# Third stage of a four-layer graph network: products of high and low fp32r parts turned into plain float32 products, with another order of all engines

**Profile.** The page is one execution under the profiler, slowest core; times in us unless marked ns, Lnnn a source line. Parts: engine busy times, 40 slices in busy tenths (PEclk is TensorE's granted clock), DMA queues, the critical chain, the costliest instruction groups (busy, mean ns, idle before and its releaser), DMA issues.

```text
span 1153.3 us, 20529 instructions
## 1 busy us (share of the span) xinstructions
PE 1094.6 (95%) x6736; PEld 961.6 (83%) x6736; DVE 941.3 (82%) x2940; ACT 908.7 (79%) x1971; POOL 587.4 (51%) x652
## 2 busy tenths in 40 slices
PE   5999999788999999999999999999999999999866
PEld 3888988676888888888888888888888888888755
DVE  6999833257898988999899998989899988899853
ACT  3888855366888888888888888888888888888753
POOL 2333200125665666665556666666666666665531
PEclk9999999798999999999999999999999999999987
DMA  5666579812111111121111222211111111111000
GB/s 155 217 214 216 194 218 296 249 47 65 47 57 56 56 56 57 56 65 57 57 56 57 64 74 68 65 58 57 56 56 57 56 57 56 57 38 38 10 10 18
DMA packets 70267, 99.17 MB, mean 86 GB/s; under 512 B 6673, under 2 KB 28305, under 8 KB 70161
## 3 DMA queue, kind: packets, MB, share of 16 engines
q1 hardware_dynamic: 70160, 97.87, 26.9%
HBM read 63.76 MB, written 34.08 MB: 85 GB/s over the span
## 4 chain that ended last, share of the span: by engine, by line
PE 86%; DVE 5%; ACT 4%; issue 2%; POOL 2%; DMA 2%; POOLq 0%; SPq 0%; DVEq 0%; ACTq 0%
PE bank L444 26%; PE bank L473 14%; PE bank L461 9%; PE bank L463 9%; PE bank L462 9%; PE bank L450 6%; PE bank L492 2%; PE bank L494 2%; PE bank L562 1%; PE bank L567 1%; PE bank L539 1%; PE bank L605 1%; PE bank L544 1%; PE bank L455 1%; PE bank L609 1%
## 5 line engine op out<-in xcount | busy, mean ns | idle before, releaser
L444 PE MATMUL bank<-weights,silu 128*128 128x128 f32 x1024 | 142.4, 284 | 3.0 <-DVE silu L1258 1.5
L444 PEld LDWEIGHTS bank<-weights,silu 128*128 128x128 f32 x1024 | 130.9, 197 | 10.4 <-DVE silu L1258 2.0
L1407 POOL TENSOR_TENSOR perceptron<-perceptron,rms_wide 128x512 f32<-128x512 f32 x32 | 41.3, 1292 | 163.0 <-ACT perceptron L827 163.0
L1451 POOL TENSOR_TENSOR h_lo<-h,h_hi 128x512 fp32r<-128x512 f32 x32 | 41.0, 1280 | 77.5 <-ACT h_hi L855 77.5
L872 ACT ACTIVATE agg_hi<-bank 128x512 fp32r<-128x512 f32 x32 | 19.1, 598 | 64.2 <-PE bank L444 64.2
L1411 POOL TENSOR_TENSOR h_less_n<-h,candidate 128x512 f32<-128x512 f32 x32 | 42.2, 1318 | 49.1 <-ACT candidate L838 49.0
L461 PE MATMUL bank<-h_hi,weights_hi 128*128 128x512 f32 (+1 forms) x128 | 59.3, 463 | 7.9 <-POOL h_lo L1451 7.4
L1425 POOL TENSOR_TENSOR masked<-masked,adj 128x512 f32<-128x512 f32 x32 | 46.9, 1466 | 38.8 <-ACT masked L863 38.8
L473 PE MATMUL bank<-weights,h_col 128*128 128x256 f32 x256 | 62.3, 387 | 2.1 <-ACT h_col L941 2.1
L473 PE MATMUL bank<-weights,h 128*128 128x256 f32 x256 | 62.6, 389 | 1.6 <-ACT h L906 1.6
L473 PE MATMUL bank<-first_weights,h_first 128*128 128x256 f32 x256 | 60.7, 380 | 0.0
(11 more groups left out here) (262 smaller groups left out, 3995.3 us busy)
## 6 DMA issues: line engine op xcount, KB each, us to landing
adj_rows<-in_adj_rows_dram SPq DMA_DIRECT2D x34, 256.0 KB, 3.7
y_dram<-y_out SPq DMA_DIRECT2D x34, 256.0 KB, 3.3
x_first<-in_x_dram SPq DMA_DIRECT2D x32, 256.0 KB, 2.9
h_dram<-h_first SPq DMA_DIRECT2D x32, 256.0 KB, 2.0
message_dram<-told SPq DMA_DIRECT2D x32, 256.0 KB, 2.0
h<-h_dram SPq DMA_DIRECT2D x32, 256.0 KB, 2.8
y_main<-y_dram SPq DMA_DIRECT2D x32, 256.0 KB, 2.7
adj<-in_adj_dram SPq DMA_DIRECT2D x32, 256.0 KB, 2.7
```

What stands on the lines that cost most here:

```text
L444: last = pe.matmul(out[:, b, :], lhs(b), rhs(b), start=start and b == 0, stop=stop, skip_group_check=True)
L1407: pool.tensor_tensor(hidden[3][:, :, :], hidden[3][:, :, :], rms_wide[:, :, :], ALU.mult).then_inc(scaled_3_ready, 1)
```

**Timings so far.**

| | before |
|---|---|
| median of three runs | 1154.0 us |
| the profiled execution, span of its trace | 1155.09 us, 1153.3 us |
| TensorE matmul busy | 1094.6 us (95%), 6736 records |
| VectorE busy | 941.3 us (82%) |
| ScalarE busy | 908.7 us (79%) |
| GpSimd busy | 587.4 us (51%) |
| chain that ended last, by engine | PE 86%, DVE 5%, ACT 4% |
| HBM read, written | 63.76 MB, 34.08 MB |

**Task.**

```python
# layer 0, h = relu(layernorm(x))
h1 = relu(bn(conv1d(h.T, conv1_w, 0)));  h2 = bn(conv1d(h1, conv2_w, 8))      # 17 taps
x_conv = relu(h2 + h.T).T
s = h @ w_se.T + b_se
A = exp(-(sq[:, :, None] + sq[:, None, :] - 2 * s @ s.T))                      # s has 3 columns
x_nmp = A @ relu(h @ w_msg.T + b_msg)                                           # with adj as mask
gi = concat([x_conv, x_nmp]) @ w_ih.T + b_ih;  gh = h @ w_hh.T + b_hh           # 3 x 128 columns each
r, z = sigmoid(gi_r + gh_r), sigmoid(gi_z + gh_z)
out = (1 - z) * tanh(gi_n + r * gh_n) + z * h
# layer 1
f_hom = norm * (adj @ (norm * (h @ theta)));  gate = sigmoid(h @ W_t + b_t)
out = elu(gate * f_hom + (1 - gate) * (h @ W_h))
# layer 2
h = layernorm(h) * gamma + beta
out = h_in + relu((adj @ h) @ W_rel + b_rel + h @ W_root)
# layer 3
agg = epsilon * h + adj @ h
out = silu(rmsnorm(agg @ W1 + b1) * rms_weight) @ W2 + b2                       # W1 128x512, W2 512x128
```

**Modification.** The parts are gone: no high and low weights, no high and low tiles of `h0`, `nmp`, `x_conv`, `agg` and gram, and none of the operations that made them. Each of the fifteen products is one plain float32 matmul of 512 columns. The steps of the third stage stand in another order on every engine, some at another lag (TensorE has six turns of lag where it had five), with other banks of PSUM and other waits to suit. Stages one and two lose only the making of the split weights.

```diff
-            def parts_product(out, a_hi, a_lo, hi, lo, start, stop):
-                pe.matmul(out, a_hi, hi, start=start, stop=False, skip_group_check=True)
-                pe.matmul(out, a_hi, lo, start=False, stop=False, skip_group_check=True)
-                return pe.matmul(out, a_lo, hi, start=False, stop=stop, skip_group_check=True)
-
-            def split_product(out, name, skip, hi, lo, start=True, stop=True, width=P):
-                part = slice(SPLIT[name] + skip, SPLIT[name] + skip + width)
-                return parts_product(out, weights_hi[:, part], weights_lo[:, part], hi, lo, start, stop)
+            def product(out, name, skip, tile, start=True, stop=True, width=P):
+                part = slice(WIDE[name] + skip, WIDE[name] + skip + width)
+                return pe.matmul(out, weights_wide[:, part], tile, start=start, stop=stop, skip_group_check=True)
...
-                    parts_product(bank[2][:, :, :], gram_hi[:, :], gram_lo[:, :], agg_hi[:, :, :], agg_lo[:, :, :], True, True).then_inc(gram_done, 1)
-                    split_product(bank[0][:, :, :], "W1", 0 * P, agg_hi[:, :, :], agg_lo[:, :, :]).then_inc(hidden_done, 1)
...
+                    product(bank[5][:, :, :], "W1", 0 * P, agg[:, :, :]).then_inc(hidden_done, 1)
...
+                    pe.matmul(bank[1][:, :, :], gram[:, :], agg[:, :, :], start=True, stop=True).then_inc(gram_done, 1)
...
-            turns(turn3, GROUPS, 5)
+            turns(turn3, GROUPS, 6)
...
-                    act.activation(agg_hi[:, :, :], bank[2][:, :, :], ACT.Copy)
-                    act.activation(agg[:, :, :], bank[2][:, :, :], ACT.Copy).then_inc(agg_ready, 1)
+                    act.activation(agg[:, :, :], bank[3][:, :, :], ACT.Copy).then_inc(agg_ready, 1)
...
-                    act.activation(x_conv_hi[:, :, :], conv_sum[:, :, :], ACT.Relu, bias=bn_bias[:, 1:2]).then_inc(x_conv_steps, 1)
...
-                    act.activation(h0_hi[g % 2][:, :, :], h0[g % 3][:, :, :], ACT.Copy).then_inc(h0_hi_ready, 1)
...
-                    act.activation(nmp_hi[:, :, :], bank[4][:, :, :], ACT.Copy).then_inc(nmp_hi_ready, 1)
+                    act.activation(nmp[:, :, :], bank[5][:, :, :], ACT.Copy).then_inc(nmp_ready, 1)
...
-                    dve.tensor_tensor(agg_lo[:, :, :], bank[2][:, :, :], agg_hi[:, :, :].bitcast(F32), ALU.subtract).then_inc(agg_lo_ready, 1)
...
-                    dve.tensor_tensor(nmp_lo[:, :, :], bank[4][:, :, :], nmp_hi[:, :, :].bitcast(F32), ALU.subtract).then_inc(nmp_lo_ready, 1)
...
-                    dve.tensor_tensor(x_conv_lo[:, :, :], conv_sum[:, :, :], x_conv_hi[:, :, :].bitcast(F32), ALU.subtract).then_inc(x_conv_lo_ready, 1)
...
-                    pool.tensor_tensor(h0_lo[g % 2][:, :, :], h0[g % 3][:, :, :], h0_hi[g % 2][:, :, :].bitcast(F32), ALU.subtract).then_inc(h0_lo_ready, 1)
```

More of the change, by code:

```diff
@@ L36 @@
 PER = 4
-PIECES = 4
 GROUPS = GRAPHS // PER
@@ L386, in turn3 @@
             def turn3(t):
-                g = t.back(1)
+                g = t.back(7)
                 if g.real:
[L389 to L404, removed]
+                    sp.wait_ge(result_ready, g.upto())
+                    sp.dma_start(d_out[:, g.n, :, :], result[:, :, :]).then_inc(stored, 16)
                 g = t.back(1)
@@ L426, in turn3 @@
                     sp.dma_start(y_main[g % 2][:, :, :], d_y[0:P, PER * g.n:PER * (g.n + 1), :]).then_inc(y_loaded[g % 2], 16)
[L427 to L432, removed]
+            turns(turn3, GROUPS, 7)
             sp.wait_ge(stored, 16 * GROUPS)
@@ new lines, in turn3 @@
+                g = t.back(2)
+                if g.real:
+                    product(bank[3][:, :, :], "ih", 2 * P, conv_sum[:, :, :], start=False).then_inc(gates_done, 1)
+                g = t.back(6)
+                if g.real:
+                    pe.wait_ge(silu_ready, g.steps(4, 4))
+                    per_graph(bank[0], lambda b: silu[1][:, b, :], lambda b: weight("W2", P, 1 * P), start=False, stop=False).then_inc(out_1_done, 1)
+                g = t.back(3)
+                if g.real:
+                    pe.wait_ge(f_hom_steps, g.steps(2, 2))
+                    per_graph(bank[4], lambda b: adj[g % 4][:, b, :], lambda b: f_hom[:, b, :]).then_inc(hom_done, 1)
@@ L629, in turn3 @@
+                if g.real:
+                    pe.wait_ge(hid_ready, g.steps(1, 4))
+                    product(bank[5][:, :, :], "W1", 2 * P, agg[:, :, :]).then_inc(hidden_done, 1)
+                g = t.back(1)
+                if g.real:
+                    pe.wait_ge(rest_loaded[g % 2], g.transfers(2))
+                    per_graph(bank[1], lambda b: y_rest[g % 2][:, b, :], lambda b: waves_rest[:, :], start=False).then_inc(conv2_done, 1)
                     if g.first: pe.wait_ge(pads_ready, 1)
@@ new lines, in turn3 @@
+                if g.real:
+                    pe.wait_ge(gru_steps, g.steps(2, 2))
+                    if g.past(3): pe.wait_ge(hid_ready, g.steps(3, 4, 3))
+                    turned(bank[5], gru).then_inc(gru_turned, 1)
+                g = t.back(1)
+                if g.real:
+                    product(bank[4][:, :, :], "hh", 0 * P, h0[g % 3][:, :, :], stop=False)
+                g = t.back(5)
+                if g.real:
+                    product(bank[3][:, :, :], "W1", 1 * P, agg[:, :, :]).then_inc(hidden_done, 1)
@@ L1143, in turn3 @@
             def turn3(t):
+                g = t.back(3)
+                if g.real:
+                    for b in range(PER):
+                        last = dve.bn_stats(norm2.stats[:, b, :], x2[:, b, :])
+                    last.then_inc(norm2_moments_steps, 1)
                 g = t.back(2)
                 if g.real:
-                    dve.wait_ge(f_het_steps, g.steps(2, 2))
-                    dve.wait_ge(hom_done, g.upto())
-                    for b in range(PER):
-                        last = dve.scalar_tensor_tensor(out=hom[:, b, :], in0=bank[2][:, b, :], scalar=deg_scale[:, b:b + 1],
-                                                        in1=f_het[:, b, :], op0=ALU.mult, op1=ALU.subtract)
@@ L1156, in turn3 @@
+                    dve.tensor_tensor(x1[:, :, :], bank[5][:, :, :], x_in[g % 3][:, :, :], ALU.add).then_inc(x1_ready, 1)
+                g = t.back(3)
+                if g.real:
+                    dve.wait_ge(norm2_moments_steps, g.steps(1, 2))
+                    dve.sem_inc(dve_held, 1)
+                    for b in range(PER):
+                        last = dve.bn_aggr(norm2.moments[:, b, :], norm2.stats[:, b, :])
+                    last.then_inc(norm2_moments_steps, 1)
                 g = t.back(4)
@@ L1170, in turn3 @@
-                g = t.back(4)
+                    dve.wait_ge(x1_ready, g.upto())
+                    for b in range(PER):
+                        last = dve.bn_stats(norm1.stats[:, b, :], x1[:, b, :])
+                    last.then_inc(norm1_moments_steps, 1)
+                g = t.back(5)
                 if g.real:
@@ L1186, in turn3 @@
-                g = t.back(3)
-                if g.real:
-                    dve.wait_ge(conv_rel_done, g.steps(1, 2))
-                    if g.past(1): dve.wait_ge(x3_b2_ready, g.upto(1))
-                    dve.tensor_tensor(x3[:, 2:4, :], bank[2][:, 1:PER:2, :], row("rel")[:, 2:4, :], ALU.add)
-                    dve.wait_ge(conv_rel_done, g.steps(2, 2))
-                    dve.tensor_tensor(x3[:, 0:2, :], bank[6][:, 1:PER:2, :], row("rel")[:, 0:2, :], ALU.add).then_inc(x3_0_ready, 1)
-                    dve.wait_ge(x3_0_ready, g.upto())
-                    dve.scalar_tensor_tensor(out=x3[:, :, :], in0=x3[:, :, :], scalar=0.0, in1=x2_h2[:, :, :],
-                                             op0=ALU.max, op1=ALU.add).then_inc(x3_ready, 1)
-                    dve.wait_ge(x3_ready, g.upto())
-                    for b in range(PER):
-                        last = dve.bn_stats(norm3.stats[:, b, :], x3[:, b, :])
-                    last.then_inc(norm3_moments_steps, 1)
@@ L1200, in turn3 @@
-                g = t.back(2)
-                if g.real:
-                    dve.wait_ge(elu_exp_ready, g.upto())
-                    dve.scalar_tensor_tensor(out=x2[:, :, :], in0=elu_neg[:, :, :], scalar=-1.0, in1=elu_pos[:, :, :],
-                                             op0=ALU.add, op1=ALU.add).then_inc(x2_ready, 1)
-                g = t.back(3)
-                if g.real:
-                    dve.wait_ge(norm3_moments_steps, g.steps(1, 2))
-                    dve.sem_inc(dve_held, 1)
-                    for b in range(PER):
-                        last = dve.bn_aggr(norm3.moments[:, b, :], norm3.stats[:, b, :])
-                    last.then_inc(norm3_moments_steps, 1)
@@ L1212, in turn3 @@
-                g = t.back(2)
-                if g.real:
-                    dve.wait_ge(x2_ready, g.upto())
-                    for b in range(PER):
-                        last = dve.bn_stats(norm2.stats[:, b, :], x2[:, b, :])
```

(101 more changed lines are left out.)

579 lines of the change are left out of this document (255 added, 324 removed).

**Predicted.** The prediction took TensorE to bound the steady third stage, with VectorE, ScalarE and GpSimd work off the path. Its sum was 1154 + 80 (dearer products) - 2 (net at the stage's ends) = 1232 us, range 1219 to 1247.

**Effect.** Slower: a run takes 4.6% more time than it did.

The changed kernel takes 1205.77 us (median of four runs, 1204.55 to 1207.81) where the kernel before takes 1154.76 us: ratio 1.0459, 95% interval 1.044 to 1.0478 (1154.76 us is the median of four runs, one more than the three given above). It is 51 us slower, and the forecast was 78 us slower (range 1219 to 1247 us). Measured again later, the ratio was 1.0442 (1.0422 to 1.0462).

A forecast was written before the change was run, and what follows sets the result against it.

The forecast's parts named there:

- Slower, because TensorE bounds the stage: Steady third stage: TensorE busy 200.00 of 200 us in unbroken matmuls, so group time is their sum; slower by over 0.3%: 0.95.
- The price of a product: Fifteen third-stage products a group: three fp32r matmuls 0.70 us, one plain about 0.86 us; each loses 0.16 to 0.17 us.
- The term of 80 us: Third stage, TensorE: dearer plain products cost 2.5 us a group, 80 us over 32 groups.
- What comes back: Ends of the third stage, where TensorE waits: absorbed price and shorter chains, against more lag, net -2 us.
- shorter chains: Ends of the third stage: the chains of agg, nmp and x_conv give back a microsecond or two each.
- a longer pipeline: Third stage: the sixth turn of lag may take as much as the shorter chains give back.
- another order: Third stage: of the reordering, the forecast counted only the sixth turn of lag, as a possible cost within the net -2 us.
- The other side: If a plain 512-column matmul took at most 0.70 us: about 1150 us; faster by over 0.3%: 0.03, within 0.3%: 0.02.

**Why the prediction was right in direction and wrong in size.**

**Slower, because TensorE bounds the stage: right.** The prediction said that the third stage is a row of matmuls without gaps, so that the time of a group is the sum of its matmuls, and that three fp32r matmuls are cheaper than one plain float32 matmul of the same 512 columns. The main cause of the slowdown is this price: with the products alone made plain, in the old order and with all operations on the parts still made, the kernel took 1225.3 us beside 1152.0 us, 73 us more. The other way round, with the fp32r price put back in the new order, it took 1137.8 us. The Trainium skill, page "FP8 and Floating Point Precision", section "TensorE Precision Notes", says that true FP32 takes four passes through the array; by passes alone, and with one pass for an fp32r matmul, four against three, a product would become a third dearer, an estimate from that page. The traces show 0.86 us against 0.70 us, 22 to 23% more: one fp32r matmul takes 0.23 to 0.235 us, more than a quarter of the plain one.

**The price of a product: right.** 0.86 us for a plain product was worked out from products of 256 columns and measured as 0.86 us. The three fp32r matmuls were put at 0.70 us, so that each product loses 0.16 to 0.17 us, a group 2.5 us and 32 groups 80 us. In the old order the turn grew from 27.31 to 29.62 us, 2.31 us or 0.154 us a product; in the new order the turn with three fp32r matmuls a product is 27.21 us and the one with plain products 29.63 us, 2.42 us or 0.161 us a product. Over 32 groups that is 74 to 77 us. The term of 80 us was 3 to 6 us too large, mostly by rounding up.

**What comes back: the step that failed.** The prediction put the net of everything else, the start and the end of the stage, at -2 us: part of the price absorbed, shorter chains worth a microsecond or two each, a longer pipeline taking as much. The runs show about -20 us, in two parts.

- *The removed part operations, about -8 us.* In the old order with plain products the kernel took 1225.3 us with them and 1217.0 us without. In the steady turns they cost nothing (770.1 us for 26 turns either way), as the prediction said. 3.1 us of the gain lie ahead of the stage's first message product, where TensorE's first product waited 7.63 us for the low part of `h0` and without parts 5.40 us for the transfer of `h0`. 5.5 us lie at the end, where a second copy and a subtraction of 1.2 us together stood between agg and its products. Of these 5.5 us only 1.0 us was shorter waits of TensorE, and the rest was that the same matmuls ran at a mean granted clock of 0.96 instead of 0.92. Why the clock was higher is open.
- *The new order, about -11 us.* The old order with plain products and without parts took 1217.0 us (ratio 1.0557 to the kernel before), the changed kernel 1205.8 us (1.0459, and 1.0442 when measured again). The two stretches up to the sixth message product hold 7.9 us of it (349.5 against 341.6 us), the end 1.9 us. TensorE's waits over the whole span are 8.6 us shorter (52.8 against 44.2 us). In the early turns of the old order TensorE waited 2.36 and 2.85 us for the normalised tile of layer 1, as the matmuls between belonged to groups that were not there yet, and the granted clock fell to half of full speed behind these waits: 0.84 from 250 to 275 us, that is partly at 1.2 instead of 2.4 GHz, where the changed kernel shows 1.00. The records of four matmuls behind the first wait span 3.51 us there and 1.89 us at full clock. With two products moved into that gap in the old order, the stretch from the first to the sixth message product fell from 122.1 to 118.6 us and those records span 1.99 us; nearly all of this gain came with the clock (0.99 for 0.94 in that stretch), as the waits stayed at 7.1 us for 7.4. On the clock the Trainium skill, page "TensorE: Matmul & The Clock Gate", Part 1, says that "the default state is throttled, and activity releases the throttle". The trace of the old order agrees as far as the clock fell behind waits of 2.36 and 2.85 us; but in the kernel with two products moved it stayed at 1.00 from 250 to 275 us although TensorE waited 2.59 us there, so the length of one wait does not decide it.

The prediction read "another order" as a possible cost in the lag and gave the start of the stage, which it did not have among its rows, no number of its own; it knew of the idle time at the end (35.17 us busy of the last 53) and gave it no more than a microsecond or two a chain. The ends did absorb a little of the price: in the old order with the parts still made, the stretches outside the 26 steady turns cost 12.5 us more than before (1.5 + 10.2 + 0.8), where six groups at 2.31 us make 13.9 us.

**The sum.** 1154.8 + 73.4 - 8.3 - 11.2 = 1208.7 us against 1205.8 us measured. The rest of 3 us is within what single runs of one kernel differ by. The traces of the kernel before and of the changed one give the same account by another way. The matmuls at full clock are 71.6 us more work. TensorE's waits, the span less its busy time, fell from 58.7 to 44.2 us. The time it was busy at the half clock fell from 37.5 to 24.8 us, half of which is lost, so 6.4 us came back. 71.6 - 14.5 - 6.4 = 50.7 us, and the spans differ by 50.8 us. So the 20 us that the prediction put at 2 are about two thirds waits and one third clock.

What stays open is how the 11 us divide between the order of the products, the banks and the lags, since no run changed the lags or the banks alone, and the one move of two products that was tried made the kernel slower as a whole (ratio 1.0686 to the kernel before). Nor do the shares simply add: with three fp32r matmuls a product, order and missing parts together gave 14.2 us and not 20.

**The other side.** The prediction's way to a time near 1150 us needed a plain product of 512 columns at no more than 0.70 us. It took 0.86 us.

**What to carry to other kernels.**

Where TensorE has no gap, price each product from start to start of the records and not by their durations: three fp32r matmuls of 512 columns take 0.70 us and one plain float32 matmul 0.86 us here, so splitting by hand paid, as the parts were made on engines with time to spare. Taking 100 us of work off other engines (63 us off VectorE and 40 us off ScalarE here) brought nothing in the steady turns, but a pipeline has a start and an end. There TensorE waits for chains of the other engines, and a wait can be paid twice when the clock falls behind it. Read those two stretches by themselves before giving them a number, and take the steady turn from two neighbouring turns, since an average over all groups (27.1 us in the kernel before) lies below it (27.3 us).

**What the runs showed of the hardware that was not expected.**

One fp32r matmul of 512 columns takes 0.23 to 0.235 us from start to start, while a quarter of the plain float32 matmul of 512 columns is 0.215 us.

Moving two products within a turn of TensorE that had no gap, with the same matmuls in it, made every turn 0.68 us longer: a full row of matmuls says nothing of how near the next wait is. The wait that opened shows as 0.25 us in the profile and cost 0.42 us from start to start, since a matmul's record lasts beyond the start of the next when they follow without a gap.

The granted clock fell to half behind waits of 2.36 and 2.85 us in one order, and stayed full around a wait of 2.59 us in another.

The kernel before took 1150.0 us at a mean granted clock of 0.985 and 1156.8 us at 0.979, on one and the same chip. Its medians on two chips (1151.96 and 1155.32 us) lie within that spread, which is why the shares of parts and order above are good to a few microseconds only.
